# ScalarE copies both banks of turned probabilities in the last unit of the 8-wide attentions

### Which function is being tuned?

```python
def _L1_xattn_ref(query, key, value, mask, Wq, bq, Wk, bk, Wv, bv, Wo, bo):
    B, L, D, H = (4, 256, 128, 16)
    HD = D // H                                   # 8
    ...
    scores = jnp.einsum('bhqd,bhkd->bhqk', Q, K) * scale
    scores = scores + _alibi_slopes(H)[None, :, None, None] * dist[None, None]
    scores = jnp.where(mask, scores, -jnp.inf)
    attn = jax.nn.softmax(scores, axis=-1)
    out = jnp.einsum('bhqk,bhkd->bhqd', attn, V)
    out = out.transpose(0, 2, 1, 3).reshape(B, L, D)
    return out @ Wo.T + bo
...
x = x + _L1_xattn_ref(_layernorm(x, axis=-1), ctx_1024, ctx_1024, mask_1x1xSxS2_bk0, ...)
...
x = x + _L3_xattn_ref(_layernorm(x, axis=-1), ctx_1024, ctx_1024, mask_BxSxS2_ik0, ...)
```

### Which lines change?

In the attentions with 8-wide heads (`not wide`), the bank of the very last unit is copied by ScalarE, after its copy of the unit before, with the same waits and the same semaphore; VectorE skips that copy and goes on to the reciprocal and the spread of the second half's sums. All other units, and the attention of block 0, stay as they were.

```diff
@@ att_act @@
                             act.wait_ge(sm_[a + "_pv"], (g - 4) // 2 + 1)
                         act.copy(pts[g % 4], bT[g % 2][:, :]).then_inc(sm_[a + "_ptA"], 1)
+                if not wide and p == NP:
+                    g = 2 * NP - 1
+                    act.wait_ge(sm_[a + "_pt"], g + 1)
+                    act.wait_ge(sm_[a + "_pv"], (g - 4) // 2 + 1)
+                    act.copy(pts[g % 4], bT[g % 2][:, :]).then_inc(sm_[a + "_ptD"], 1)
                 if wide and p == 0:
                     l0_values_act(act)
@@ att_dve @@
                 if wide and p == 1:
                     l0_values_dve(dve)
-                if 1 <= p <= NP:
+                if 1 <= p <= NP and (wide or p < NP):
                     g = 2 * p - 1
                     dve.wait_ge(sm_[a + "_pt"], g + 1)
                     if g >= 4:
```

### What does the profiler show before the change?

The page is one execution under the profiler, slowest core; times in us unless marked ns, Lnnn a source line. Parts: engine busy times, 40 slices in busy tenths (PEclk is TensorE's granted clock), DMA queues, the critical chain, the costliest instruction groups (busy, mean ns, idle before and its releaser), DMA issues.

```text
span 339.7 us, 5517 instructions; the slowest of 8 cores (336.8 to 339.7 us)
## 1 busy us (share of the span) xinstructions
PE 228.1 (67%) x1805; PEld 180.3 (53%) x1805; DVE 217.4 (64%) x1125; ACT 98.2 (29%) x288; POOL 19.2 (6%) x51
## 2 busy tenths in 40 slices
PE   5999999999999798888950000000280569899771
PEld 4856669799899555775840000000270229799550
DVE  0366752555343676474476999999999888544554
ACT  0467850522221689324233000000000001231660
POOL 2000001000002400101102000000000000001200
PEclk9999999999999999999985555555575557999995
DMA  7999999500004920000000000000100000000000
GB/s 175 287 332 260 280 337 311 127 0 2 0 2 104 296 97 0 3 2 0 2 2 12 17 6 0 1 0 2 25 19 0 0 1 2 0 0 3 0 3 8
DMA packets 11998, 23.07 MB, mean 68 GB/s; under 512 B 3385, under 2 KB 5569, under 8 KB 11586
## 3 DMA queue, kind: packets, MB, share of 16 engines
q1 hardware_dynamic: 11970, 22.73, 22.8%
HBM read 22.03 MB, written 0.07 MB: 65 GB/s over the span
## 4 chain that ended last, share of the span: by engine, by line
PE 47%; DVE 34%; issue 9%; ACT 6%; DMA 2%; POOL 1%; SPq 0%; POOLq 0%; DVEq 0%; ACTq 0%
PE bank L293 7%; PE bank L690 7%; DVE arena L1205 7%; DVE best L1201 6%; DVE best L1195 5%; PE bank L676 4%; PE bank L371 4%; ACT probs L448 3%; DVE arena L1376 3%; PE bank L355 3%; PE bank L567 3%; PE bank L1468 2%; PE bank L393 2%; PE bank L1479 2%; DMA arena<-w_wk 2%
## 5 line engine op out<-in xcount | busy, mean ns | idle before, releaser
L293 PE MATMUL bank<-ident 128*128 128x128 f32 x332 | 48.9, 307 | 72.1 <-DVE arena L1205 69.9
L293 PEld LDWEIGHTS bank<-ident 128*128 128x128 f32 x332 | 46.0, 220 | 73.4 <-issue 70.3
L1195 DVE TENSOR_TENSOR best<-arena 64x16 f32<-64x16 f32 x158 | 26.6, 168 | 7.9 <-DMA arena<-arena 2.1
L690 PE MATMUL bank<-xnT,arena 128*128 128x256 f32 x128 | 29.2, 381 | 0.6 <-DVE work L757 0.6
L1205 DVE TENSOR_TENSOR_SCAN arena<-best,arena 64x17 f32<-64x17 f32 x158 | 29.2, 185 | 0.1
L371 PE MATMUL bank<-ident,probs 128*128 128x128 f32 x160 | 24.3, 283 | 7.0 <-ACT probs L448 5.3
L448 ACT ACTIVATE probs<-logit,nmx 128x256 f32<-128x256 f32 x48 | 24.0, 500 | 12.9 <-DVE nmx L489 12.9
L371 PEld LDWEIGHTS bank<-ident,probs 128*128 128x128 f32 x160 | 16.9, 140 | 16.7 <-ACT probs L448 12.8
L690 PEld LDWEIGHTS bank<-xnT,arena 128*128 128x128 f32 x128 | 23.7, 190 | 4.0 <-DVE work L757 1.0
L757 DVE TENSOR_TENSOR work<-probs,bank 128x512 f32<-128x512 f32 x16 | 11.0, 687 | 18.0 <-ACT probs L712 17.8
L1201 DVE STREAM_SHUFFLE best<-arena 64x1 f32<-64x1 f32 x156 | 22.3, 143 | 0.0
(11 more groups left out here) (290 smaller groups left out, 390.6 us busy)
## 6 DMA issues: line engine op xcount, KB each, us to landing
arena<-w_g SPq DMA_DIRECT2D x1, 2176.0 KB, 13.4
arena<-w_u SPq DMA_DIRECT2D x1, 2176.0 KB, 19.7
arena<-w_d SPq DMA_DIRECT2D x1, 2176.0 KB, 23.0
arena<-w_w SPq DMA_DIRECT2D x1, 2048.0 KB, 17.5
arena<-w_gate SPq DMA_DIRECT2D x1, 1792.0 KB, 12.9
arena<-w_up SPq DMA_DIRECT2D x1, 1792.0 KB, 17.7
arena<-w_wk SPq DMA_DIRECT2D x1, 512.0 KB, 5.8
arena<-w_wq SPq DMA_DIRECT2D x1, 512.0 KB, 8.4
```

Source lines behind the costliest of these rows:

```text
L293: pe.matmul(bk[:, 0:P], ident[:, :], ident[:, :], start=True, stop=True)
L690: last = pe.matmul(bk[n % 2][:, c * S:(c + 1) * S], wt[:, o:o + P], xnT[:, :], start=True, stop=True)
L1195: dve.tensor_tensor(best[:, s % 2, 1:BW], cost3[:, s, 1:BW], cost3[:, s, 0:W], ALU.min).then_inc(sm_["best_ready"], 1)
```

### What were the times without the change?

| | |
|---|---|
| time, median of 3 runs | 342.78 us (341.72 to 342.86) |
| profiled execution, time | 341.87 us |
| its span, slowest core | 339.7 us (cores: 336.8 to 339.7 us) |
| TensorE matmul busy | 228.1 us (67%) |
| VectorE busy | 217.4 us (64%) |
| ScalarE busy | 98.2 us (29%) |
| the chain that ended last | TensorE 47%, VectorE 34%, issue 9%, ScalarE 6% |

### What was predicted before the run?

The prediction took the chain through VectorE's copy, reciprocal and spread, for which TensorE waits, to set the end of both 8-wide attentions. Closing 0.91 + 0.93 = 1.84 us gives 342.78 - 1.84, about 340.9 us, range 339.8 to 342.3 us.

### Faster or slower?

Change in run time: -0.76%.

| | before | after |
|---|---|---|
| time, median of 6 executions each | 342.85 us (341.72 to 359.72; 342.84 us without the longest) | 340.17 us (339.43 to 341.37) |
| ratio, with 95% interval | | 0.9924 [0.9896, 0.9953] |
| profiled execution, time | 341.87 us | 339.43 us |
| its spans by core | 336.8 to 339.7 us | 335.8 to 337.3 us |
| mean of the 8 spans | 338.5 us | 336.5 us |

The changed kernel is faster by 0.76% [0.47%, 1.04%], about 2.6 us of 342.85; the mean span of the profiled executions fell by 2.0 us.

The account below looks back on a forecast made before the run.

Parts of the forecast that it names:

- Where the time was lost: Ends of both 8-wide attentions: TensorE idles 0.91 and 0.93 us behind VectorE's copy; both gaps close nearly whole.
- The order of events: Attention ends: reciprocal and spread, 0.74 us together, run during the last bank's turn; TensorE then goes straight to the sums.
- The size of a place: Each attention end gains its TensorE gap: 0.91 us first, 0.93 us near the kernel's end, 1.84 us together.
- The part of ScalarE: Last bank's copy: idle ScalarE takes 0.56 us instead of VectorE's 0.69 us, finishing before TensorE wants the bank.
- The total: Whole kernel: 342.78 - 1.84, about 340.9 us, a gain of 0.55%; chance 0.54 for faster by over 0.5%.
- The way to no gain: Behind the first attention: earlier start costs the slowest core clock, 1.45 to 2.9 us; chance 0.42 for within 0.5%.

### Why was the prediction right?

The main cause of the measured gain is the order of VectorE's work at the end of the two attentions. Before, VectorE copied the last bank of turned (transposed) probabilities (0.69 us) ahead of the reciprocal and the spread of the sums, which depend on nothing but exponentials finished before that bank was full; TensorE stood still for it. With the copy out of the way the time from the last exponential to the last normalisation fell from 3.45 to 2.48 us in block 1 and from 3.39 to 2.42 us in block 3, on all 8 cores. The stages behind the alignment of block 2 shifted on some cores, which is told below; no other stretch changed by more than it differs between cores.

The timeline of the kernel before, slowest core: the read-out of the last sum, the last-but-one product and the last normalisation of block 1, then the last-but-one product of block 3 and the copy behind it:

```profile
134.98 0.19 ACT L448 ACTIVATION_READ_ACCUMULATOR probs<-logit,nmx 128x1 f32 x1
...
135.81 0.64 PE L405 MATMUL bank<-probsT,work 128*32 128x256 f32 x8
...
138.43 0.42 DVE L524 TENSOR_TENSOR work<-bank,rinv 128x256 f32<-128x256 f32 x1 [1.13 <-PE bank L405]
...
328.60 0.66 PE L399 MATMUL bank<-probsT,work 128*32 128x128 f32 x16
328.70 0.69 DVE L501 COPY work<-bank 128x512 f32<-128x512 f32 x1 [2.05 <-PE bank L371]
```

- **Where the time was lost: right.** The prediction read two gaps of TensorE, 0.91 us until the spread and 0.93 us until a normalisation queued behind the same copy, and said that both would close nearly whole. Both are gone from the trace after.
- **The order of events: right.** Reciprocal and spread were to run while the last bank is turned, and TensorE was to go from the product straight to the turn of the sums. After, the spread is done 0.77 us after the last bank's turn began, and the turn of the sums starts 0.57 us after the product's start.
- **The size of a place: a little short.** The sum was 0.91 + 0.93 = 1.84 us; measured were 0.97 + 0.97 = 1.94 us. The term mis-sized is the idle time. It counts from the noted end of the last product, 0.64 us after its start; where nothing blocks it, the next TensorE instruction starts 0.57 us after. From start to start the product and the turn in block 1 were 137.35 - 135.81 = 1.54 us apart before and 135.57 - 135.00 = 0.57 us after, which gives the 0.97. In block 3 they were 330.18 - 328.60 = 1.58 us apart before and 327.70 - 327.11 = 0.59 us after, 0.99 us for a stretch shorter by 0.97.
- **The part of ScalarE: overstated.** The prediction named ScalarE's shorter copy, 0.56 us, as what has the bank ready in time; it took 0.59 us there. With VectorE keeping its copy of 0.69 us, but behind the reciprocal and the spread (in block 3 behind the first half's normalisation too), the time from the last exponential to the last normalisation was 2.47 us in block 1 and 2.51 us in block 3: the engine is worth nothing in block 1 and 0.09 us in block 3. With ScalarE copying and VectorE waiting for that copy, it was 3.55 and 3.48 us, longer than before. The new engine doesn't make the gain; the freed queue does. The Trainium skill, "PSUM — Partial Sum Buffer", section "Engine vs sequencer instructions", says that the queues of ScalarE, VectorE and GpSimd are strictly first in, first out. These runs agree: in the kernel before, a reciprocal whose sums were complete started only behind the copy ahead of it, at 136.52 us, about 1.35 us after the last sum was read out.
- **The total: inside the range, larger than the forecast.** 340.17 us were measured for a forecast of 340.9, a gain of 0.76% [0.47%, 1.04%] for one of 0.55% (1.84 of 342.78 us is 0.54%). Over 7 executions of the kernel before and 9 of the changed one, all undisturbed, the mean span of a core fell by 1.99 us, about the two stretches; the slowest core, which sets the time, fell by 2.63 us. The prediction has no term for that difference of about 0.6 us, and no run shows that the change makes it. In the two profiled executions the slowest cores differ by 2.45 us: 1.94 in the two places, 0.83 ahead of the layer norm that follows block 0's attention, where nothing was changed, and 0.32 us in the other direction behind the alignment. So in this pair the surplus comes from ahead of the change, and it is luck.
- **The way to no gain: didn't come, and its price was misread.** The prediction held that an earlier start might cost the slowest core clock, up to the 2.9 us by which two cores of the kernel before differed. Of these 2.9 us, 2.55 arose ahead of the layer norm that follows block 0's attention (54.80 against 52.25 us), before anything that the change touches. What did shift lies between the alignment and block 3's attention, and mostly the other way. In the three profiled executions with the end of block 1's attention shortened this stretch took 60.4 to 60.5 us on 16 of 24 cores, in the three without on 1 of 20 undisturbed cores; the other cores took 60.9 to 61.6 us. On 7 of the 16 block 3's attention then took 1.1 us more. Over both stretches the mean core gained 0.05 us in the profiled execution of the changed kernel and 0.36 us in another one, and lost 0.03 us with VectorE's work only reordered. That the earlier start causes this is not shown, with three executions on either side.

The two copies themselves: the Trainium skill, "VectorE: DVE Perf Modes", section on the TRN2 errata, gives 172 + 512 cycles at 1.2 GHz for ScalarE and 120 + 512 cycles at 0.96 GHz for VectorE from PSUM to SBUF, an estimate of 0.57 and 0.66 us. The traces have 0.56 to 0.59 us and 0.68 to 0.69 us for these copies in blocks 1 and 3: they agree for ScalarE, and VectorE's is about 0.03 us above.

### What carries over to other kernels?

In the last pass of a pipelined loop, ask of every instruction in an engine's queue whether what comes behind it needs it; work whose inputs are ready belongs ahead of a copy that still waits for its bank. Reordering within one engine, with the copy left on VectorE, gave 1.86 of the 1.94 us here, so try that before moving work to another engine. To size such a gap take the distance from start to start of the instructions on the waiting engine, here 1.54 us against 0.57 us in block 1, rather than the idle time noted between them.

### What did the runs show of the hardware?

TensorE's clock after the alignment depends on the execution. On one core of the profiled execution of the changed kernel, core 4, it fell to the lower level, 1.2 GHz, within block 3's attention; TensorE had waited 1.28 and 0.33 us for exponentials shortly before. Cores 5 and 6 waited 1.27 and 0.33 us in the same places and kept the upper level, 2.4 GHz, so these waits alone don't make it fall. Core 4 and core 5 compared, behind the alignment and in block 3's attention (busy times by engine, then the granted clock):

```profile
core 4: us, PE busy (x) PEld busy (x) DVE busy (x) ACT busy (x) POOL busy (x), PEclk, DMA share, GB/s
...
278.00:286.00 8.00, 8.00 (x64) 7.28 (x64) 6.78 (x26) 1.61 (x4) 0.00 (x0) 0.90 0.00 0
...
317.00:321.00 4.00, 4.00 (x32) 2.77 (x30) 2.75 (x12) 3.04 (x12) 0.00 (x0) 0.57 0.01 2
```

```profile
core 5: us, PE busy (x) PEld busy (x) DVE busy (x) ACT busy (x) POOL busy (x), PEclk, DMA share, GB/s
...
278.00:286.00 8.00, 8.00 (x52) 7.62 (x51) 7.33 (x28) 1.36 (x4) 0.00 (x0) 0.65 0.00 0
...
317.00:321.00 4.00, 3.38 (x24) 2.36 (x24) 2.94 (x13) 3.76 (x14) 0.00 (x0) 1.00 0.00 0
```

Core 4 needed 18.77 us from the layer norm to the last exponential of block 3, where the others needed 17.68 to 17.70 us: 1.1 us lost. It had gained 0.6 to 1.2 us in the stretch before, 60.42 us against 61.02 to 61.57 us on five of the others, since its clock rose earlier against its work (0.90 against 0.65 between 278 and 286 us). Such cores appear in most runs (18.77 us on 1 core of 8 and on 2 of 8 with the changed kernel, on 4 of 8 with VectorE's work only reordered, on 1 of 8 with the copy on ScalarE and VectorE waiting for it, on none before), so single spans of this kernel differ by a microsecond or two for reasons that lie in no instruction. In the traces these 8 cores are the ones whose clock had risen earliest, 33.21 to 33.46 us after the start of the alignment's last forward step; on the 36 other undisturbed cores it rose 33.47 us after that start or later, and didn't fall in block 3's attention. The reason stays open.

In these traces a handoff between engines cost more than the same order within one. Behind VectorE's own copy the reciprocal of block 1 started 0.08 us before that copy's noted end (136.52 against 136.60 us); with ScalarE copying and VectorE waiting for it, the reciprocal started 0.10 us after the copy's end (137.16 against 137.06 us).
